# A decoder layer's tail with seven variances by squares, and two reductions moved to GpSimd

**Profile.** One profiled execution on the slowest core, in us unless ns is written; L12 is line 12 of the kernel. 1 busy time (PEld: TensorE's weight loads), 2 busy tenths in 40 slices (PEclk: granted clock), 3 DMA queues, 4 the chain that ended last, 5 costly groups with the idle time before them and its releaser, 6 DMA issues.

```text
span 712.8 us, 13693 instructions
## 1 busy us (share of the span) xinstructions
PE 610.6 (86%) x4226; PEld 431.2 (60%) x4226; DVE 558.6 (78%) x1341; ACT 398.4 (56%) x1068; POOL 373.8 (52%) x300
## 2 busy tenths in 40 slices
PE   0766989889889759889799999999688999999990
PEld 0445666666666537667577777777566764555430
DVE  3667898999997878999988787878877755666385
ACT  4798898999999922122112121222246872677443
POOL 1000032233232349889889999999514663455443
PEclk9898999999999969999899999999899999999996
DMA  8989989999997040184211232121209513454383
GB/s 341 387 272 300 291 225 161 171 177 153 181 178 135 7 163 13 61 169 141 66 66 66 68 131 66 66 83 60 83 6 200 149 69 116 146 163 141 128 290 122
DMA packets 68892, 103.60 MB, mean 145 GB/s; under 512 B 3888, under 2 KB 40752, under 8 KB 68336
## 3 DMA queue, kind: packets, MB, share of 16 engines
q1 hardware_dynamic: 58240, 83.77, 45.1%
q0 software_dynamic: 10608, 19.29, 11.3%
HBM read 91.99 MB, written 50.45 MB: 200 GB/s over the span
## 4 chain that ended last, share of the span: by engine, by line
PE 55%; DVE 23%; ACT 12%; issue 5%; DMA 2%; POOL 1%; SPq 0%; DVEq 0%; POOLq 0%; ACTq 0%
PE ps L1927 23%; PE ps L2151 5%; DVE probs L1174 4%; ACT probs L785 4%; PE ps L1929 3%; PE ps L1757 3%; PE ps L1766 3%; PE ps L2021 2%; PE ps L1723 2%; PE ps L2172 2%; DVE kvl L1379 2%; PE ps L1808 2%; PE ps L2195 1%; DVE prod L1387 1%; PE ps L2125 1%
## 5 line engine op out<-in xcount | busy, mean ns | idle before, releaser
L1927 PE MATMUL ps<-kvh,toep 128*128 128x512 f32 x576 | 154.9, 424 | 7.7 <-DVE prod L1387 6.2
L901 ACT ACTIVATE kvh<-kv 128x1024 fp32r<-128x1024 f32 x64 | 54.2, 847 | 173.6 <-POOL kv L606 172.3
L1927 PEld LDWEIGHTS ps<-kvh,toep 128*128 128x128 f32 x576 | 112.1, 195 | 47.1 <-issue 21.0
L606 POOL TENSOR_TENSOR kv<-x1T,ctxT 128x1024 f32 (+1 forms) x63 | 129.6, 2079 | 16.6 <-PE ps L1929 10.1
L785 ACT ACTIVATE probs<-probs,small 128x128 f32<-128x128 f32 (+1 forms) x256 | 112.4, 446 | 1.7 <-DVE small L1174 1.7
L1387 DVE TENSOR_TENSOR prod<-ps,ctxT 128x2048 f32<-128x2048 f32 x32 | 73.2, 2288 | 26.1 <-PE ps L1929 25.5
L1174 DVE CUSTOM_DVE_ANT_0 probs<-ps,maskb 128x128 f32<-128x128 f32 (+1 forms) x256 | 73.3, 352 | 13.3 <-PE ps L1757 12.7
L548 POOL TENSOR_TENSOR small<-small 128x2 f32<-128x2 f32 x7 | 5.0, 712 | 134.7 <-DVE small L1226 134.7
L1397 DVE TENSOR_REDUCE red<-prod 128x256 f32<-128x2048 f32 x32 | 73.2, 2286 | 2.3
L1927 PE MATMUL ps<-kvl,toep 128*128 128x512 f32 x288 | 71.0, 390 | 2.6 <-DVE kvl L1379 2.6
L1766 PE MATMUL ps<-ident,probs 128*128 128x128 f32 x384 | 56.3, 286 | 10.7 <-ACT probsT L794 7.8
(11 more groups left out here) (215 smaller groups left out, 1200.1 us busy)
## 6 DMA issues: line engine op xcount, KB each, us to landing
slot_dram<-kpad SPq DMA_DIRECT2D x1, 17476.0 KB, 143.8
toep_dram<-k_dram SPq DMA_DIRECT2D x1, 16384.0 KB, 67.8
toep<-toep_dram SPq DMA_DIRECT2D x16, 1024.0 KB, 5.3
w<-w_t POOLq DMA_DIRECT2D x3, 2048.0 KB, 16.1
slot_x<-slot_dram SPq DMA_DIRECT2D x39, 128.5 KB, 2.1
ctxT<-ctx_t SPq DMA_DIRECT2D x1, 4096.0 KB, 29.8
yg<-y_dram SPq DMA_DIRECT2D x16, 256.0 KB, 3.5
out<-orow SPq DMA_DIRECT2D x16, 256.0 KB, 2.1
```

The source lines that it names most:

```text
L606: nc.gpsimd.tensor_tensor(kv[:, s, mc:mc + 2, :].rearrange("p c (b j i) -> p (c b) j i", b=B, i=FI), over_i(filter_cols(x1T, h)[:, rows, : ...
L901: nc.scalar.activation(kvh[:, s, mc, :], kv[:, s, mc, :], ACT.Copy).then_inc(kvh_ready, 1)
L1927: nc.tensor.matmul(bank(s * C + lc), toep[:, q, k, part, block_], moving[:, s, mc, :], start=mc == 0 and part == 0 and not low, stop=low a ...
```

**Old kernel.**

| what | value |
|---|---|
| median of 3 runs | 716.03 us (715.24 to 718.29) |
| the profiled execution | 714.58 us, its span 712.8 us |
| granted TensorE clock, mean | 0.957 |
| busy: TensorE, VectorE, ScalarE, GpSimd | 86%, 78%, 56%, 52% |
| chain that ended last: TensorE, VectorE, ScalarE | 55%, 23%, 12% |
| tail: first `y2` addition to the end of the last tile's variance | 675.89 to 705.63 us |
| VectorE's sum of a head's products (L1397, 2048 to 256 values) | 2286 ns |
| GpSimd's products of 1024 values (L606) | 2052 ns |
| GpSimd's addition of 256 values (L624) | 833 ns |
| first transposes of `convT` (L1968) start | 504.82 us |

**Computes.**

```python
x = _layernorm(x + attn(x, w_qkv, w_proj))
x = _layernorm(x + xattn(x, k, skip, ctx, ctx))      # 32 heads of 8 channels
x = _layernorm(x + moe(x, gate, w1, w2, w3, ...))    # 8 experts, 2 per token, and a shared one

# in xattn: a causal convolution by FFT, then a sum over i
kv = vr[:, :, :, None, :] * x2r[:, :, None, :, :]
y = irfft(rfft(kv) * k_f)[..., :L] + kv * skip
out = einsum('bhijl,bhil->bhjl', y, x1r)

def _layernorm(x, axis=-1, eps=1e-05):
    m, v = mean(x), var(x)
    return (x - m) / sqrt(v + eps)
```

**Modification.** Odd tiles up to 13 no longer use the batch-norm instructions in the tail: VectorE adds with a running sum, ScalarE squares the centred values and sums them, and GpSimd scales that sum and adds epsilon. The rings of `y2` and of its small values have eight places. The shared expert's matmuls of tiles 10 to 15 stand at other places in TensorE's order, and the banks of the early tiles are two instead of four. At the end of the second block, GpSimd adds up the products of heads 30 and 31 in three passes, in place of VectorE's one instruction; the first transposes stand between the high and low matmuls of head 31; the shift of the first group stands ahead of head 31's product.

```diff
--- before.py
+++ after.py
@@ -39,6 +39,8 @@
 ROW = D // 2 + 1
 ZPAD = ROW
 RING = 12
+YRING = 8
+BY_SQUARES = (1, 3, 5, 7, 9, 11, 13)
 ORDER = [b * TB + half for half in range(TB) for b in range(B)]
 
 
@@ -249,7 +251,6 @@
         biased, top8, idxf, onehot = part(GT * E_N), part(GT * E_N), part(TOP * GT), part(TOP * GT * E_N)
         picked, slot8, slotf = part(TOP * GT * E_N), part(GT * E_N), part(TOP * GT)
         weight = part(GROUPS * TOP * GT)
-        ystats, ymv, yvare, yrstd, ynmr = ([part(n) for a in range(4)] for n in (6, 2, 1, 1, 1))
         chosen = at("chosen", 86.25, [P, GROUPS, GT * E_N], BF16)
         chosen_sum = at("chosen_sum", 86.5, [P, GROUPS, E_N], BF16)
         idx8 = at("idx8", 205, [P, GT * E_N], U32)
@@ -274,7 +275,11 @@
         spare_row = at("spare_row", 200.875, [P, SLOTS], F32)
         hrow = at("hrow", 117, [P, 3, HID], BF16)
         spare, y_row = at("spare", 86.5625, [P, 8], F32), at("y_row", 86.59375, [P, 8], U32)
-        y2 = at("y2", 0, [P, 4, D], F32)
+        y2 = at("y2", 0, [P, YRING, D], F32)
+        squares = at("squares", 16, [P, 2, D], F32)
+        ysmall = at("ysmall", 24, [P, YRING, 13], F32)
+        ystats, ymv, yvare, yrstd, ynmr, ysum, ysq = ([ysmall[:, a, o:o + n] for a in range(YRING)] for o, n in (
+            (0, 6), (6, 2), (8, 1), (9, 1), (10, 1), (11, 1), (12, 1)))
         orow = at("orow", 120, [P, 4, D], F32)
         tab = at("tab", 120, [P, 1024], F32)
         over, n_tiles, upto, n_upto = tab[:, 0:128], tab[:, 128:136], tab[:, 136:200], tab[:, 200:208]
@@ -342,7 +347,9 @@
             "sum_ready", "y2_ready", "yvar_ready", "yrstd_ready", "ynmr_ready", "out_ready"))
         stored = [sem("stored%d" % a) for a in range(4)]
         early_ready, early_added = sem("early_ready"), sem("early_added")
+        ysq_ready, yeps_ready = sem("ysq_ready"), sem("yeps_ready")
         parts_copied = sem("parts_copied")
+        psum_step = sem("psum_step")
         front_step, dve_waited, pool_waited = sem("front_step"), sem("dve_waited"), sem("pool_waited")
 
         W13_EARLY = 4
@@ -381,7 +388,7 @@
             return bank(5 + s % 2)
 
         def sum_bank(pos):
-            return bank(pos % 4 if pos < EARLY else (7, 4, 5, 6, 2, 3, 0, 1)[(pos - EARLY) % 8])
+            return bank(pos % 2 if pos < EARLY else (7, 4, 5, 6, 2, 3, 0, 1)[(pos - EARLY) % 8])
 
         WORK, OUT = (4, 5, 7), 6
 
@@ -682,10 +689,24 @@
             nc.gpsimd.affine_select(out=lower8[:, :, :], in_=lower8[:, :, :], compare_op=ALU.is_ge, fill=0.0,
                                     base=0, pattern=[[1, E_N], [-1, E_N]], channel_multiplier=0).then_inc(tables_made, 1)
 
-            for h in range(FH - 3, FH - 1):
-                add_filter(h, h % 2)
+            def sum_filter(h, s):
+
+                n = h - (FH - 2)
+                parts = prod[:, :].rearrange("p (n j i) -> p n j i", n=CB, i=FI)
+                pool.wait_ge(prod_ready, h + 1)
+                nc.gpsimd.tensor_tensor(parts[:, :, :, 0:4], parts[:, :, :, 0:4], parts[:, :, :, 4:8],
+                                        ALU.add).then_inc(psum_step, 1)
+                pool.wait_ge(psum_step, 2 * n + 1)
+                nc.gpsimd.tensor_tensor(parts[:, :, :, 0:2], parts[:, :, :, 0:2], parts[:, :, :, 2:4],
+                                        ALU.add).then_inc(psum_step, 1)
+                pool.wait_ge(psum_step, 2 * n + 2)
+                pool.wait_ge(conv_ready, h - 1)
+                nc.gpsimd.tensor_tensor(red[:, s, :, :], parts[:, :, :, 0], parts[:, :, :, 1], ALU.add).then_inc(red_ready, 1)
+
+            add_filter(FH - 3, (FH - 3) % 2)
+            sum_filter(FH - 2, (FH - 2) % 2)
+            add_filter(FH - 2, (FH - 2) % 2)
             lower_sw13(0)
-            lower_sw13(2)
 
             def root2(g):
                 pool.wait_ge(cvar_ready, g + 1)
@@ -705,6 +726,8 @@
                         xrow(n).bitcast(F32), None).then_inc(scattered[n // TOP % (RING // TOP)], 16)
 
             root2(0)
+            lower_sw13(2)
+            sum_filter(FH - 1, 1)
             add_filter(FH - 1, 1)
             root2(1)
             pool.wait_ge(filtered, FH)
@@ -741,10 +764,17 @@
                 place_slots(s)
 
             def root3(pos):
-                pool.wait_ge(yvar_ready, pos + 1)
-                nc.gpsimd.tensor_tensor(yrstd[pos % 4], yvare[pos % 4], half, ALU.pow).then_inc(yrstd_ready, 1)
+                a = pos % YRING
+                if pos in BY_SQUARES:
+                    pool.wait_ge(ysq_ready, BY_SQUARES.index(pos) + 1)
+                    nc.gpsimd.tensor_scalar(yvare[a], ysq[a], 1.0 / D, LN_EPS, ALU.mult, ALU.add).then_inc(yeps_ready, 1)
+                    pool.wait_ge(yeps_ready, BY_SQUARES.index(pos) + 1)
+                else:
+                    pool.wait_ge(yvar_ready, pos + 1)
+                nc.gpsimd.tensor_tensor(yrstd[a], yvare[a], half, ALU.pow).then_inc(yrstd_ready, 1)
                 pool.wait_ge(yrstd_ready, pos + 1)
-                nc.gpsimd.tensor_scalar(ynmr[pos % 4], ymv[pos % 4][:, 0:1], yrstd[pos % 4], -1.0, ALU.mult,
+
+                nc.gpsimd.tensor_scalar(ynmr[a], ymv[a][:, 0:1], yrstd[a], 1.0 if pos in BY_SQUARES else -1.0, ALU.mult,
                                         ALU.mult).then_inc(ynmr_ready, 1)
 
             for pos in range(TILES):
@@ -1032,14 +1062,26 @@
                 if s >= 2:
                     y_copy(s - 2)
 
+            def square3(pos):
+                a = pos % YRING
+                act.wait_ge(yvar_ready, pos + 1)
+                nc.scalar.activation(squares[:, BY_SQUARES.index(pos) % 2, :], y2[:, a, :], ACT.Square, bias=ymv[a][:, 0:1],
+                                     accum_out=ysq[a]).then_inc(ysq_ready, 1)
+
             def normalise3(pos):
+                a = pos % YRING
                 act.wait_ge(ynmr_ready, pos + 1)
                 if pos >= 4:
                     act.wait_ge(stored[pos % 4], 16 * (pos // 4))
-                nc.scalar.activation(orow[:, pos % 4, :], y2[:, pos % 4, :], ACT.Identity, bias=ynmr[pos % 4],
-                                     scale=yrstd[pos % 4]).then_inc(out_ready, 1)
-
-            for pos in range(TILES):
+                nc.scalar.activation(orow[:, pos % 4, :], y2[:, a, :], ACT.Identity, bias=ynmr[a],
+                                     scale=yrstd[a]).then_inc(out_ready, 1)
+
+            for pos in BY_SQUARES:
+                square3(pos)
+                if pos >= 2:
+                    normalise3(pos - 2)
+                normalise3(pos - 1)
+            for pos in range(BY_SQUARES[-1], TILES):
                 normalise3(pos)
 
 
@@ -1439,14 +1481,12 @@
             with dve.Fori(FH // 8, FH // 2 - 1) as r:
                 for s in range(2):
                     reduce_filter(r * 2 + s, s, True)
-            reduce_filter(FH - 2, (FH - 2) % 2, False)
+            multiply_filter(FH - 2, (FH - 2) % 2)
 
 
             dve.wait_ge(gate_in, 32)
             dve.wait_ge(tables_made, 9)
             fr = Count(dve, front_step)
-            nc.vector.reduce_sum(one_of[:, :], ident[:, :].rearrange("p (c e) -> p e c", c=C)[:, 0:E_N, :],
-                                 axis=AX.X).then_inc(tables_made, 1)
 
             def residual2(g, i):
                 pos = g * GT + i
@@ -1578,9 +1618,10 @@
             for i in range(GT):
                 residual2(0, i)
             moments2(0)
+            shift2(0)
             multiply_filter(FH - 1, (FH - 1) % 2)
-            shift2(0)
-            sum_filter(FH - 1, (FH - 1) % 2)
+            nc.vector.reduce_sum(one_of[:, :], ident[:, :].rearrange("p (c e) -> p e c", c=C)[:, 0:E_N, :],
+                                 axis=AX.X).then_inc(tables_made, 1)
             residual2(1, 0)
             residual2(1, 1)
             lower_x2T(0)
@@ -1661,18 +1702,26 @@
                 hidden(s)
 
             def residual3(pos):
+                a = pos % YRING
                 dve.wait_ge(sum_ready, pos + 1)
-                if pos >= 4:
-
-                    dve.wait_ge(out_ready, pos - 3)
-                nc.vector.tensor_tensor(y2[:, pos % 4, :], sum_bank(pos), x1[:, ORDER[pos], :],
+                if pos >= YRING:
+
+                    dve.wait_ge(out_ready, pos - YRING + 1)
+                if pos in BY_SQUARES:
+                    nc.vector.tensor_tensor_reduce(y2[:, a, :], sum_bank(pos), x1[:, ORDER[pos], :], 1.0, 0.0, ALU.add,
+                                                   ALU.add, ysum[a]).then_inc(y2_ready, 1)
+                    dve.wait_ge(y2_ready, pos + 1)
+
+                    nc.vector.tensor_scalar(ymv[a][:, 0:1], ysum[a], -1.0 / D, None, ALU.mult).then_inc(yvar_ready, 1)
+                    return
+                nc.vector.tensor_tensor(y2[:, a, :], sum_bank(pos), x1[:, ORDER[pos], :],
                                         ALU.add).then_inc(y2_ready, 1)
                 dve.wait_ge(y2_ready, pos + 1)
-                fr.done(nc.vector.bn_stats(ystats[pos % 4], y2[:, pos % 4, :]))
```

(19 more changed lines are left out.)

**Estimate beforehand.** The prediction took the tail's end to be set first by TensorE, from tile 10 by VectorE, and the switch by the shift ScalarE awaits. Sum: 716.0 - 6.3 (tail) - 2.2 (switch) = 707.5 us, range 704.5 to 711.5.

**Outcome.** The edit saved 0.75% of the run time.

The changed kernel took 709.26 us, the median of four runs (707.47 to 711.91), beside 715.63 us for the kernel before in four runs (714.10 to 718.29). The ratio is 0.9925 with a 95% interval of 0.9898 to 0.9952, so it is faster by 0.5 to 1.0%, or 3.4 to 7.3 us.

A forecast was written before the change was run, and what follows sets the result against it.

The forecast's parts named there:

- the switch: Second to third block: first shift starts near 511.4 us instead of 513.57 us, and about 2.2 us of gain survives.
- VectorE's shorter time per tile in the tail: Tail: nine tiles at 1.75 us and seven at 0.9 us make 22 us against 29.8 us; 6.3 us taken as gain.
- the 2.15 us rhythm of the middle tiles: Middle of the tail: the ring of eight and earlier TensorE pairs remove TensorE's rhythm, put at 2.2 us per tile.
- The price of a tile by squares: Tail, VectorE: 0.69 us for 512 columns, plus the sum's read and a small scale, about 0.9 us a tile.
- ScalarE: Tail: seven squares of 1.0 us beside sixteen normalisations of 0.81 us, 20 us in all, nearly as long as VectorE.
- The shared expert's matmuls that TensorE does early, behind tiles 1 and 2,: Tail: these two late pairs hold tiles 2 and 3 back by about 1.4 us.
- GpSimd's three passes: At the switch: about 4 us by the table's prices, ending near 519 us, as the first group's partial logits come.
- The fear that strided passes cost 4 us each: Strongest way to slower: first routing delayed by 5 us, ScalarE swallows most of the tail's gain, 718 us; slower 0.02.

**Why the prediction came close, and where it was wrong.**

The prediction was 707.5 us with a range of 704.5 to 711.5, from 6.3 us gained in the tail and 2.2 us at the switch to the third block; 709.26 us was measured. Its forecast of a faster kernel held, but the second of its two terms came to nothing.

**The main cause of the gain is VectorE's shorter time per tile in the tail, and it was predicted.** With the tail's part of the change alone the kernel took 708.62 us against 715.05 us, ratio 0.9914 (0.9880 to 0.9948); the whole change has 0.9925 (0.9898 to 0.9952). The tail, from the first `y2` addition to the end of the last variance, fell from 29.74 us to 24.15 us; in two further profiles with the same tail (of the tail's part alone, and of a run that lets the first group's shift go ahead of GpSimd, told below) it took 23.33 and 23.57 us. The prediction had 6.3 us for it; 5.6 to 6.4 us came. Without the squares, and with all the rest, it took 27.95 us: 3.8 us of the 5.6 us are the squares' (up to 4.6 us by the further profiles), and 1.8 us come from the longer ring and TensorE's new order, which together ended the 2.15 us rhythm of the middle tiles.

**The price of a tile by squares** was estimated at 0.9 us from a masked reduction of 128 and 256 columns. The next addition starts 0.80 us behind it; the instruction itself took 688 ns where 690 ns were estimated, and the read of the sum 83 ns beside the next instructions.

**ScalarE** was expected to be nearly as loaded as VectorE, with 1.0 us for a square and its sum. They took 719 and 186 ns, its busy time in the tail was 16.5 of 24.2 us, and its squares waited for VectorE. Its load did not set the end; it stands in the chain there only because its output releases the stores that are issued ahead of the late loads.

**The shared expert's matmuls that TensorE does early, behind tiles 1 and 2,** were said to hold back two tiles by 1.4 us; the waits add up to 0.8 us. What the prediction left out is the end: from the tenth to the last addition VectorE took 9.6 us, where three tiles of 0.80 and three of 1.73 us make 7.6 us. Of the 2.0 us lost, 0.7 us went to the shared expert's last matmuls on TensorE and 1.2 us to loads of routed rows that are issued behind stores in the DMA queue (0.5 and 0.7 us in the two further profiles). With these loads issued ahead of the stores these waits went, though the time did not move measurably (709.86 us). The errors nearly cancel, which is luck: 22 us and 1.4 us were forecast for the stretch, 23.4 us in all, but the cheaper squares and the shorter early waits made up for an end that the prediction did not have. That the whole stayed in the range without the 2.2 us of the switch is owed to the range, which is 7 us wide.

**The step that failed is the switch: of the 2.2 us that were to survive there, 0.0 us came (176.97 us before and 176.96 us after, from head 31's first matmul to the first `y2` addition).** There TensorE's first transposes were moved ahead, and VectorE's first shift, a 128x4 instruction for which ScalarE's first normalisation waits, was put ahead of the last head's product. Both did start sooner, as was said. The shift started 12.4 us after head 31's first matmul, where 12.5 us was forecast and the kernel before had 14.7 us. But the shift was tacitly priced at the 0.16 us of the kernel before, and it took 2.30 us. The change puts GpSimd's subtraction of the shared weights right behind the power that releases the shift, so the two start 0.05 us apart. The shift's two inputs lie in SBUF, and so do the subtraction's. With one wait that lets the shift go first, it took 0.16 us, and it ended 2.13 us sooner than in the run where only the order of the loads was changed, in which TensorE and VectorE stood to each other as here at the switch. The stretch to the first `y2` addition was 175.84 us, 1.1 us below the kernel before, as VectorE happened to come later to head 30's product. The kernel took 706.77 us, ratio 0.9887 (0.9862 to 0.9912); that overlaps the interval of the whole change, so the gain is shown by the traces and not by the time. That the whole gain of the switch was lost in this one instruction is shown: from the shift's end to the first `y2` addition it took 162.25 us, and 162.16 us before. In the kernel before the same shift ran after both subtractions were done.

The Trainium skill states the mechanism (SBUF — State Buffer, section "Who interferes with whom"): a VectorE instruction with two SBUF inputs contends with a GpSimd instruction that reads SBUF, the one that starts first keeps the shared port for its whole length, and the other fully blocks. The trace agrees: 2.30 us beside the subtraction, 0.16 us without it. The same section says that a VectorE instruction with at most one SBUF input does not contend, outside the two-port modes; the trace agrees here too, as the head's product, which reads PSUM and SBUF, took 2.29 us beside that subtraction in the run with the shift first, its usual time.

The profile of the kernel before already showed such a stretch, and the prediction did not look for one. VectorE's subtraction of low parts (L1379) has two inputs in SBUF too; at its shortest it took 1.21 us, but 2.59 us where a product on GpSimd (L606, two in a row here) had begun 0.45 us ahead of it:

```profile
324.52 4.85 POOL L606 TENSOR_TENSOR kv<-x1T,ctxT 128x1024 f32 x2
324.97 2.59 DVE L1379 TENSOR_TENSOR kvl<-kv,kvh 128x1024 fp32r<-128x1024 f32 x1
```

**GpSimd's three passes**, by which it adds up a head's products in VectorE's place, were priced at about 4 us and took 2.37, 1.05 and 0.65 us, 4.2 us with the gaps. The fear that strided passes cost 4 us each, or that they delay the first routing, did not come true: the first group's partial logits were copied 0.5 us after the last addition to `convT`.

**What to carry to other kernels.**

When an instruction is moved sooner, look at what the other engine starts at that moment: a small VectorE instruction with both inputs in SBUF, on the path, can cost as much as the GpSimd instruction beside it. Price it by its neighbour, and let it go first by a wait if the neighbour is not urgent. In a tail of many like tiles, the gain of a cheaper tile is the saving on the limiting engine less the waits that the faster rhythm uncovers: the squares saved VectorE 0.93 us on each of seven tiles, 6.5 us, and 3.8 to 4.6 us arrived in the profiles.

**What the runs showed of the hardware.**

An addition of 512 columns with a running sum takes VectorE as long as one without (688 and 689 ns); the sum's read adds 83 ns. A 128x4 instruction on VectorE of 0.16 us stretched to 2.30 us beside one of GpSimd that had begun 0.05 us ahead. Loads of 256 KB took 4.2 us to land in the faster tail (3.5 us before), and stores 3.2 us (2.1 us before). In the run with the loads issued first, the granted TensorE clock stood at 0.50 of full speed, the lower of its two levels (1.2 and 2.4 GHz), from 541 to 544 us; from 536 to 540 us TensorE had been busy for 2.82 of 4 us. There eight gate matmuls took 1.79 us instead of 1.06 us, and the way from the shift's end to the first `y2` addition was 164.07 us instead of 162.2 us. In the profile of the whole change the clock stayed at 1.00 in the same place, though TensorE had been busy for 2.81 of 4 us in the matching stretch before it (537.8 to 541.8 us); so its busy time there does not tell the two apart, and why the clock fell in one and not in the other is open.
